# The last pair of a tiled FFN, computed by halves of its columns

### What does this kernel compute?

```python
# x: (64, 64, 512) f32; idx: (64,); weights: (200, 64, 64); w_up: (1024, 512); w_down: (512, 1024)
w = weights[idx]
hidden = einsum('bct,bcd->bdt', x, w)            # a projection per sample
def hbitlinear(v, w):                            # Hadamard transform, quantize, matmul
    v = fwht(v)                                  # normalized, along the last axis
    s = 127 / clip(max(abs(v), -1), 1e-5)        # absmax of each token
    vq = clip(round(v * s), -127, 127) / s
    sw = clip(mean(abs(w)), 1e-5)
    wq = clip(round(w / sw), -1, 1) * sw         # ternary weights
    return einsum('bsd,fd->bsf', vq, wq)
h = hbitlinear(hidden, w_up)                     # 512 -> 1024
h = square(relu(h))
return x + hbitlinear(h, w_down)                 # 1024 -> 512, residual
```

### What was edited?

The last pair, (15,1), is cut into halves of its columns. Its Hadamard matmuls and absmax go by halves of the 1024 columns, and the two maxima are joined with the floor. ScalarE quantizes the first half and VectorE the second. TensorE turns the halves apart, the first into `y_ps`, the second into `u_ps`; VectorE copies the first half and ScalarE the second. The down product goes by halves of the 512 output columns (`z_ps`, `u_ps`), one ahead of pair (15,0)'s product and one behind it. Residual and store go by halves, the first half's store on SyncE's queue and the second's on ScalarE's. The calls of GpSimd and the stores of tiles 11 to 15 change their order.

```diff
...
         zT_ps = h_flat[:, 0:T].bitcast(FP16)
         uT_ps = [y_ps[:, k, :, :, :, :].rearrange("p l s j d -> p (l s j d)").bitcast(FP16) for k in range(KP)]
+        HF, HT = F // 2, T // 2
+        uT_half = [uT_ps[1][:, 0:HF], u_ps[:, 0:HT].bitcast(FP16)]
+        o_half = [z_ps[:, 0:HT], u_ps[:, T:T + HT]]
         s_cond = sem("cond_loaded")
         s_x = sems("x_loaded", NX)
...
             def load_down(u):
                 sp.dma_start(w_raw[1][:, u * WQ:(u + 1) * WQ].rearrange("p (a n) -> p a n", a=1),
                              w_down_v[:, u:u + 1, :]).then_inc(s_wraw[1][u], 16)
+            def store_half(h):
+                sp.wait_ge(s_outhalf[h], 1)
+                sp.dma_start(out_v[:, KP * TILES - 1:KP * TILES, h * HT:(h + 1) * HT],
+                             out_sb[(TILES - 1) % NO][1][:, h * HT:(h + 1) * HT].rearrange("p (o t) -> p o t", o=1))\
+                    .then_inc(s_storehalf[h], 16)
             def store(t, k):
                 sp.wait_ge(s_out[k], t + 1)
...
             store(9, 1)
             store(10, 1)
             store(10, 0)
+            store(11, 0)
             store(11, 1)
-            store(11, 0)
-            store(12, 0)
             store(12, 1)
             store(13, 1)
+            store(12, 0)
             store(13, 0)
             store(14, 0)
+            store_half(0)
+            store(14, 1)
             store(15, 0)
-            store(14, 1)
-            store(15, 1)
             for i in range(NO):
                 for k in range(KP):
-                    sp.wait_ge(s_store[i][k], 16 * (TILES // NO))
+                    sp.wait_ge(s_store[i][k], 16 * (TILES // NO - (1 if (i, k) == (NO - 1, 1) else 0)))
+            for h in range(2):
+                sp.wait_ge(s_storehalf[h], 16)
         @block.gpsimd
         def _(pool):
...
             g_last(13, 1)
             u_unscale(11, 1)
             g_last(14, 1)
+            u_unscale(12, 1)
             u_unscale(12, 0)
             u_unscale(13, 0)
             g_last(14, 0)
-            u_unscale(12, 1)
             g_last(15, 1)
+            g_last(15, 0)
+            u_unscale(14, 0)
             u_unscale(13, 1)
             u_unscale(14, 1)
-            u_unscale(14, 0)
-            g_last(15, 0)
             u_unscale(15, 1)
             u_unscale(15, 0)
...
                 act.sem_inc(s_turn, 1)
                 act.dma_start(uqT[t % 2][:, k, :, :], uq[t % 2][:, k, :], transpose=True)\
                     .then_inc(s_uqT[t % 2][k], 16)
+            def store_half_too(h):
+                act.wait_ge(s_outhalf[h], 1)
+                act.dma_start(out_v[:, KP * TILES - 1:KP * TILES, h * HT:(h + 1) * HT],
+                             out_sb[(TILES - 1) % NO][1][:, h * HT:(h + 1) * HT].rearrange("p (o t) -> p o t", o=1))\
+                    .then_inc(s_storehalf[h], 16)
+            def quant_half():
+                u_turned(act, TILES - 3, 1)
+                act.wait_ge(s_umul[1], TILES)
+                nc.scalar.activation(uq[(TILES - 1) % 2][:, 1, 0:HF], h_flat[:, 0:HF], ACT.Copy,
+                                     scale=u_mul[:, TILES - 1, 1:2]).then_inc(s_uqhalf[0], 1)
+            def copy_half_too(h):
+                act.wait_ge(s_o[1], TILES - 2)
+                act.wait_ge(s_uturnhalf[h], 1)
+                nc.scalar.activation(uqT[(TILES - 1) % 2][:, 1, 4 * h:4 * h + 4, :].rearrange("p m n -> p (m n)"),
+                                     uT_half[h], ACT.Copy).then_inc(s_uqThalf[h], 1)
             def quant_u(t, k):
                 if t >= 2:
...
             turn_u(14, 1)
             quant_u(14, 0)
             turn_u(14, 0)
+            quant_half()
             quant_u(15, 0)
-            quant_u(15, 1)
+            copy_half_too(1)
+            store_half_too(1)
         @block.tensor
         def _(pe):
...
                     mm = nc.tensor.matmul(home[:, c * P:(c + 1) * P], p8[t % 2][:, c, k * P:(k + 1) * P],
                                           had_sb[:, :], start=True, stop=True)
                 mm.then_inc(s_u[k], 1)
+            def had_half(h):
+                pe.wait_ge(s_uq[1], TILES - 1)
+                pe.wait_ge(s_p8[1], 2 * TILES)
+                for c in range(4 * h, 4 * h + 4):
+                    mm = nc.tensor.matmul(h_flat[:, c * P:(c + 1) * P], p8[(TILES - 1) % 2][:, c, P:2 * P],
+                                          had_sb[:, :], start=True, stop=True)
+                mm.then_inc(s_uhalf[h], 1)
+            def turn_half(h):
+                if h == 0:
+                    pe.wait_ge(s_yb, 2 * TILES)
+                else:
+                    pe.wait_ge(s_uq[0], TILES)
+                pe.wait_ge(s_uqhalf[h], 1)
+                for m in range(4):
+                    mm = nc.tensor.transpose(uT_half[h][:, m * P:(m + 1) * P],
+                                             uq[(TILES - 1) % 2][:, 1, (4 * h + m) * P:(4 * h + m + 1) * P], ident[:, :])
+                mm.then_inc(s_uturnhalf[h], 1)
+            def down_half(c):
+                if c == 0:
+                    pe.wait_ge(s_out[1], TILES - 1)
+                for h in range(2):
+                    pe.wait_ge(s_uqThalf[h], 1)
+                for m in range(FC):
+                    mm = nc.tensor.matmul(o_half[c], uqT[(TILES - 1) % 2][:, 1, m, :],
+                                          w_downT[:, m, c * HT:(c + 1) * HT],
+                                          start=(m == 0), stop=(m == FC - 1))
+                mm.then_inc(s_ohalf[c], 1)
             def last_turn(k):
                 pe.wait_ge(s_yb, 2 * TILES)
...
             down(12, 1)
             had_u(14, 0)
             down(13, 0)
-            had_u(15, 1)
+            had_half(0)
+            had_half(1)
             down(13, 1)
             had_u(15, 0)
             down(14, 1)
+            turn_half(0)
             down(14, 0)
+            turn_half(1)
             last_turn(0)
-            last_turn(1)
+            down_half(0)
             down(15, 0)
-            down(15, 1)
+            down_half(1)
         @block.vector
         def _(dve):
...
                                         g2[:, :, 0:2, :].rearrange("p h a n -> p h (a n)"),
                                         g2[:, :, 2:4, :].rearrange("p h a n -> p h (a n)"),
                                         (ALU.add, ALU.subtract)[n]).then_inc(s_p4, 1)
+            def absmax_half(h):
+                dve.wait_ge(s_uhalf[h], 1)
+                nc.vector.tensor_reduce(u_maxhalf[:, h:h + 1], h_flat[:, h * HF:(h + 1) * HF], AX.X, ALU.max,
+                                        apply_absolute_value=True).then_inc(s_umaxhalf, 1)
+            def floor_halves():
+                dve.wait_ge(s_kappa, TILES)
+                dve.wait_ge(s_umaxhalf, 2)
+                nc.vector.tensor_scalar(u_floored[:, :], u_maxhalf[:, 0:1], kappa[:, TILES - 1, 1, 1:2],
+                                        u_maxhalf[:, 1:2], ALU.max, ALU.max).then_inc(s_ufloor, 1)
+                dve.wait_ge(s_ufloor, 1)
+                nc.vector.tensor_scalar(u_abs[:, TILES - 1, 1:2], u_floored[:, :], STEP, None, ALU.mult)\
+                    .then_inc(s_uabs[1], 1)
+            def quant_half_too():
+                u_turned(dve, TILES - 3, 1)
+                dve.wait_ge(s_umul[1], TILES)
+                nc.vector.tensor_scalar(uq[(TILES - 1) % 2][:, 1, HF:F], h_flat[:, HF:F], u_mul[:, TILES - 1, 1:2],
+                                        None, ALU.mult).then_inc(s_uqhalf[1], 1)
+            def copy_half(h):
+                dve.wait_ge(s_o[1], TILES - 2)
+                dve.wait_ge(s_uturnhalf[h], 1)
+                nc.vector.tensor_copy(uqT[(TILES - 1) % 2][:, 1, 4 * h:4 * h + 4, :].rearrange("p m n -> p (m n)"),
+                                      uT_half[h]).then_inc(s_uqThalf[h], 1)
+            def residual_half(c):
+                if c == 0:
+                    dve.wait_ge(s_store[(TILES - 1) % NO][1], 16 * ((TILES - 1) // NO))
+                    dve.wait_ge(s_x[(TILES - 1) % NX], 16 * ((TILES - 1) // NX + 1))
+                dve.wait_ge(s_udeq[1], TILES)
+                dve.wait_ge(s_ohalf[c], 1)
+                cols = slice(c * HT, (c + 1) * HT)
+                nc.vector.scalar_tensor_tensor(
+                    out=out_sb[(TILES - 1) % NO][1][:, cols], in0=o_half[c], scalar=u_deq[:, TILES - 1, 1:2],
+                    in1=xs[(TILES - 1) % NX][:, 1, cols], op0=ALU.mult, op1=ALU.add).then_inc(s_outhalf[c], 1)
             def u_absmax(t, k):
                 dve.wait_ge(s_u[k], t + 1)
...
             u_floor(14, 0)
             u_invert(14, 0)
             residual(13, 0)
+            absmax_half(0)
+            absmax_half(1)
+            floor_halves()
+            u_invert(15, 1)
             residual(13, 1)
-            u_absmax(15, 1)
             u_absmax(15, 0)
-            u_floor(15, 1)
             u_floor(15, 0)
             u_invert(15, 0)
-            u_invert(15, 1)
+            quant_half_too()
```

(5 more changed lines are left out.)

### What did one profiled run look like?

The page is one execution under the profiler, slowest core; times in us unless marked ns, Lnnn a source line. Parts: engine busy times, 40 slices in busy tenths (PEclk is TensorE's granted clock), DMA queues, the critical chain, the costliest instruction groups (busy, mean ns, idle before and its releaser), DMA issues. The chain is left out here.

```text
span 258.4 us, 6363 instructions
## 1 busy us (share of the span) xinstructions
PE 250.6 (97%) x2218; PEld 208.8 (81%) x2218; DVE 206.6 (80%) x344; ACT 146.9 (57%) x210; POOL 107.9 (42%) x135
## 2 busy tenths in 40 slices
PE   8999999999999999999999999999999999989994
PEld 8988898989888788778997788878898887757651
DVE  0468599979998597897878987989898898999482
ACT  0279797577445756375657275555775647551330
POOL 1000008580707336260807353472935545686710
PEclk9999999999999999999999999999999999999999
DMA  4995162264383272846634981364446757435523
GB/s 109 356 373 186 40 193 54 55 189 91 65 205 97 43 209 57 173 107 156 105 89 124 205 210 26 74 195 83 127 80 86 201 115 133 124 92 109 126 109 137
DMA packets 63442, 34.31 MB, mean 133 GB/s; under 512 B 53554, under 2 KB 53682, under 8 KB 63410
## 3 DMA queue, kind: packets, MB, share of 16 engines
q10 hardware_dynamic: 48370, 12.95, 27.4%
q1 hardware_dynamic: 15040, 20.95, 25.2%
HBM read 13.70 MB, written 8.39 MB: 85 GB/s over the span
## 5 line engine op out<-in xcount | busy, mean ns | idle before, releaser
L373 POOL TENSOR_TENSOR p<-g 128x512 f32<-128x512 f32 x64 | 80.8, 1286 | 126.8 <-DVE g L1245 126.8
L911 PE MATMUL h_ps<-zqT,w_upT 128*128 128x256 f16 x512 | 63.5, 273 | 0.0
L934 PE MATMUL u_ps<-had_sb,p 128*128 128x128 f32 x480 | 59.0, 276 | 1.8 <-ACT uq L566 1.8
L934 PEld LDWEIGHTS u_ps<-had_sb,p 128*128 128x128 f32 x480 | 56.6, 192 | 4.7 <-ACT uq L566 3.2
L966 PE MATMUL o_ps<-w_downT,uqT 128*128 128x512 f16 x240 | 56.7, 379 | 0.2 <-DVE uqT L1219 0.2
L911 PEld LDWEIGHTS h_ps<-zqT,w_upT 128*128 128x128 f16 x512 | 49.4, 98 | 7.8
L566 ACT ACTIVATE uq<-u_ps,u_mul 128x1024 f16<-128x1024 f32 x30 | 33.4, 1112 | 33.9 <-DVE u_mul L1263 27.9
L526 ACT ACTIVATE g<-h_ps 128x512 f32<-128x512 f32 x64 | 37.3, 594 | 25.9 <-PE h_ps L911 18.9
L1252 DVE TENSOR_REDUCE u_max<-u_ps 128x1 f32<-128x1024 f32 x30 | 36.6, 1220 | 11.9 <-PE u_ps L934 11.6
L966 PEld LDWEIGHTS o_ps<-w_downT,uqT 128*128 128x128 f16 x240 | 23.4, 98 | 22.3 <-issue 0.4
L1240 DVE TENSOR_TENSOR g<-g 128x1024 f32<-128x1024 f32 x32 | 40.4, 1288 | 1.0 <-issue 0.7
(11 more groups left out here) (54 smaller groups left out, 136.5 us busy)
## 6 DMA issues: line engine op xcount, KB each, us to landing
xs<-in_x_dram SPq DMA_DIRECT2D x16, 512.0 KB, 4.2
out_dram<-out_sb SPq DMA_DIRECT2D x32, 256.0 KB, 2.4
w_raw<-in_L_ffn_w_down_dram SPq DMA_DIRECT2D x4, 512.0 KB, 6.7
w_raw<-in_L_ffn_w_up_dram ACTq DMA_DIRECT2D x2, 512.0 KB, 5.9
w_raw<-in_L_ffn_w_up_dram SPq DMA_DIRECT2D x2, 512.0 KB, 6.7
ws<-in_L_cond_weights_dram SPq DMA_DIRECT2D x62, 16.0 KB, 2.4
uqT<-uq ACTq DMA_TRANSPOSE x30, 3.2
zqT<-zq ACTq DMA_TRANSPOSE x15, 3.3
```

The source lines that it names most:

```text
L373: nc.gpsimd.tensor_tensor(new[:, :, m, :], old[:, :, 0, :], old[:, :, 1, :], (ALU.add, ALU.subtract)[m]).then_inc(s_p8[k], 1)
L911: mm = nc.tensor.matmul(h_ps[:, u % 2, i, :].rearrange("p (k n) -> p k n", k=KP), w_upT[:, q, f * P:(f + 1) * P], zqT[t % NZT][:, :, q, :] ...
L934: mm = nc.tensor.matmul(home[:, c * P:(c + 1) * P], p8[t % 2][:, c, k * P:(k + 1) * P], had_sb[:, :], start=True, stop=True)
```

### How fast was the old version?

| | |
|---|---|
| median of 3 runs | 260.02 us (259.32 to 260.18) |
| profiled execution | 260.16 us, span 258.4 us |
| granted TensorE clock | 1.000 |
| PE busy | 250.6 us (97%) |
| DVE (VectorE) busy | 206.6 us (80%) |
| ACT (ScalarE) busy | 146.9 us (57%) |
| POOL (GpSimd) busy | 107.9 us (42%) |

### What happened to the run time?

New time over old: 0.9963, so close to no change.

The kernel after takes 258.99 us (median of 8 runs, 258.74 to 259.14) against 260.00 us before (8 runs, 259.32 to 260.36): ratio 0.9963, 95% interval 0.9952 to 0.9974, so about 1.0 us or 0.37% faster. The profiled execution took 258.76 us, with a span of 257.0 us and a granted TensorE clock of 0.999.

What follows compares the result with a forecast made beforehand. The prediction took TensorE to bound the last 28 us, with only the tail behind (14,0)'s product shortenable. Savings of 0.1 + 0.3 + 0.3, about 0.75 us, gave 259.2 us, range 258.4 to 260.2 us.

Steps and rivals of the forecast that it cites:

- Reading the tail from the chain: Last 28 us: TensorE products and transforms without gap up to (14,0)'s product, ending 249.73 us; only the tail behind can be shortened.
- The earlier absmax and quantizing: Last pair's absmax and quantizing run where TensorE is busy with other things anyway, so they pay nothing by themselves.
- 0.1 us on TensorE: End of TensorE's last product: 254.85 us against 254.97, nearly nothing gained; counted as 0.1 us in the sum.
- 0.33 us on the last residual: Last residual, half as wide: 0.42 us estimated from the absmax's halving (1.22 to 0.69 us), against 0.75 us; 0.33 us saved.
- 0.3 us on the last store: Last store moves 128 KB: of the 2.3 us from issue to landing, an estimated 0.3 us saved.
- The first half product: Behind (14,0)'s product: starts near 251.1 us, once ScalarE's copy of the second half is done near 251.0.
- the turn of the first half: Ahead of (14,0)'s product on TensorE: about 0.3 us, so that product ends near 250.05 us.
- The two half products: Last pair's down product: 8 matmuls of 256 columns take 1.0 us, two such halves 2.0 us against 1.74 us whole.
- The way to slower: Extra VectorE work and small stores queued with (14,1)'s push the last landing out: about 261.0 us; slower by over 0.3%: 0.09.

### Why was the prediction right, and where its steps were off?

**The main cause** of the 1.0 us is the time and place that the last pair, (15,1), gets at the end; that it is cut adds nothing to this. Before, the product of (14,0) was followed by 1.61 us without another one (249.73 to 251.34 us), in which TensorE only turned the last two pairs and then waited for VectorE: a residual, and a copy behind it. After, (15,1) gets its scale early, it is quantized and its first half is turned and copied while TensorE still works on tile 14, and its first half product comes ahead of (15,0)'s: 1.06 us without a product are left. That this order is enough was shown with nothing cut. With (15,1) whole in the new places the kernel took 258.91 us against 259.94 us for the kernel before beside it (ratio 0.9969, 0.9954 to 0.9984), which can't be told from the change (258.99 against 260.00 us, ratio 0.9963, 0.9952 to 0.9974), and from the end of (14,1)'s product to that of its last one TensorE needed 6.08 us instead of 6.98, without a gap.

**Cutting, on top of the order, gives nothing that the traces show.** The tail, from the end of (14,1)'s product to the end of the span, is TensorE's step to its last product and the end behind it (last residual and store):

| us: TensorE + end = tail | (15,0)'s product first | (15,1)'s product first |
|---|---|---|
| (15,1) whole | 6.98 + 3.43 = 10.41 (before) | 6.08 + 3.45 = 9.53 |
| (15,1) cut | 7.23 + 2.83 = 10.06 | 6.66 + 2.93 = 9.59 (after) |

All kernels of this table but the one before have the early scale. In the old order the cut gives 0.35 us. In the new one it costs 0.06 us: the end is 0.52 us shorter, and TensorE's step is 0.58 us longer. So of the 0.82 us that the change's tail gained, 0.50 us come at the end, through the cut, and 0.32 us on TensorE, where the same order gives 0.90 us with the pair whole. TensorE's 0.58 us are three things: the turn ahead of (14,0)'s product is 0.22 us shorter, the stretch behind that product is 0.61 us longer (1.06 against 0.45 us), and the products behind it are 0.19 us longer (3.65 against 3.46 us). Lines of the timeline after show that stretch (start us, us, engine, line, operation, out<-in):

```profile
247.38 0.75 DVE L1345 TENSOR_SCALAR uq<-h_ps,u_mul 128x512 f16<-128x512 f32 x1
...
247.56 1.11 ACT L609 ACTIVATE uq<-u_ps,u_mul 128x1024 f16<-128x1024 f32 x1 [3.11 <-DVE u_mul L1378]
...
249.42 0.61 PE L1017 MATMUL y_ps<-ident,uq 128*128 128x128 f16 x8
...
249.68 0.60 ACT L602 ACTIVATE uqT<-u_ps 128x512 f16<-128x512 f16 x1 [1.01 <-PE u_ps L998]
...
250.42 1.03 PE L1008 MATMUL z_ps<-w_downT,uqT 128*128 128x256 f16 x8 [0.39 <-ACT uqT L602]
```

The second half is quantized only at 248.13 us, and the part of `u_ps` into which it is turned is free only when ScalarE has quantized (15,0) from there, at 248.67 us. Both are later than the start of (14,0)'s product (247.63 us), so its turn comes behind that product, and ScalarE's copy behind the turn: TensorE turns until 250.03 us and idles 0.39 us more. The 0.06 us are from one trace each, and the timed ratios don't tell the two kernels apart.

**Reading the tail from the chain held.** The time was forecast to come from the end alone, behind the last products of tile 14. Reordering only the calls of GpSimd, the stores and the weights' waits gave a ratio of 1.0004 (0.9989 to 1.0019) and a tail of 10.39 us, against 10.41 us before.

**The earlier absmax and quantizing pay only together with the new order.** The forecast held that they "pay nothing by themselves", as they run where TensorE is busy with other work. By themselves that fits the runs: with the early scale and the pair cut, but (15,0)'s product first, TensorE was without a product for 1.62 us behind (14,0)'s, as before (1.61 us); with the pair whole and last this was not tried. With the last two pairs swapped and the scale and turn left late, the tail was 10.15 us, a gain of 0.26 us. With both it was 9.53 us, a gain of 0.88 us. Late, the quantizing ended 1.24 us behind the end of (14,1)'s product, so the turn could not stand ahead of (14,0)'s product without holding TensorE up; early, it ended 2.25 us ahead of that end. The forecast left this joint effect out, and with it the chance that the order could do without the cut. That 0.26 and 0.62 us are the two parts rests on one trace each; two traces of tails with the same calls on TensorE and VectorE differed by 0.02 us.

**The terms, one by one.** The forecast was 259.2 us (258.4 to 260.2), from 0.1 us on TensorE, 0.33 us on the last residual and 0.3 us on the last store. The term that was mis-sized most is TensorE's: put at "nearly nothing gained", it was 0.32 us (6.98 to 6.66). The first half product started 3.01 us after (14,1)'s end, 0.1 us sooner than thought, as the turn of the first half took 0.22 us and not 0.3. The two half products took 1.03 + 0.89 = 1.92 us where 2.0 had been taken from other matmuls of 256 columns; back to back, in the old order, they took 0.87 + 0.89 us. The last residual took 0.48 us where 0.42 had been estimated from the halving of the absmax (1.22 to 0.69 us): its 256 columns less save 751 - 483 = 268 ns, which by these two widths leaves an estimated 215 ns that don't shrink. Its step gained 0.30 us (0.87 to 0.57), where 0.33 was forecast. The step of the last store gained 0.20 us where 0.3 was forecast; the 2.3 us taken for this store was the median of the last stores, and the last one itself had landed 2.0 us after its issue. The sum was 0.82 us where about 0.75 was forecast: TensorE's term too small and the other two too large, so that it came so near is in part luck.

The Trainium skill, "VectorE: DVE Perf Modes", section "Mode 1× (REGULAR) — the baseline", has one result per cycle for fp32 and PSUM operands, and its "Specifications" a clock of 0.96 GHz: 256 columns less would save an estimated 256 / 0.96 = 267 ns, and the traces' 268 ns agree.

The Trainium skill, "DMA: Bandwidth & Descriptors", section "Anatomy of one DMA — SWDGE (gpsimd) path", fits about 2.0 us plus bytes / 436 GB/s for transfers that GpSimd issues; by that the 128 KB less would save an estimated 0.30 us. Here, on ScalarE's queue, the half store that ended the kernel landed in 1.8 us, and with the pair's two halves stored in one the last store landed in 2.1 us. The difference agrees. The whole time does not: by that fit 128 KB take an estimated 2.3 us, so the fixed part is smaller here, and the measurement decides.

**The way to slower did not come.** It was feared that small stores, queued with that of (14,1), would push the last landing out. The last half store landed 1.8 us after its issue, sooner than any whole store in these tails (2.0 us at best). VectorE's extra work (half a quantizing, half a copy) did not hold up the residual of (14,0): it started 0.14 us behind its product, 0.12 us before.

### What carries over to other kernels?

At the tail, look first at what the bottleneck engine waits for between its last products, and find the pair that doesn't depend on the latest residual: let its scale, turn and copy run under the products before, and put its product first. Try that order with whole tiles before cutting; cutting shortens the last link, but it can add links to the chain, and here, on top of the order, it gained 0.52 us at the end and lost 0.58 us on TensorE. Work that is moved where the bottleneck is busy may pay nothing alone and still be what lets another step leave a later gap: price the two together.

### What did the runs show that was not expected?

Executions reach the tail at times that differ by more than the whole effect. In the seven traces (before, after, five experiments), in which TensorE has the same matmuls in the same order up to there, the product of (14,1) ended between 246.80 and 248.25 us, and in 31 runs the kernel before took 259.23 to 260.66 us. So the span of a single profile can mislead: the run with the whole pair first has a span of 257.7 us and the one with only the other calls reordered 257.6 us, though the first has the shorter tail by 0.86 us and the lower median by 0.89 us. Tails from a common event, with several timed runs beside them, told them apart: 9.53 against 10.39 us, and 258.91 against 259.80 us. Where in the 247 us the scatter arises was not tried.
